# Dense steps of a graph kernel: squares and their row sums on ScalarE, loads of x issued by ScalarE's program

## The chip, the core and the metric

The kernel runs on one core of one Trainium2 chip. A core has TensorE (PE, matrix products), VectorE (DVE), ScalarE (ACT), GpSimd (POOL), SyncE (SP, which here only issues transfers), an on-chip memory SBUF of 128 partitions, the accumulator memory PSUM of 8 banks, and 16 DMA engines that are shared by all issuing programs. The metric is device time in microseconds (us); lower is better.

## The reference, cut to what matters

Two graph layers with residual and layer norm run over x of 50000 rows by 128. There are 12500 edges, sorted by destination. A node without an incoming edge gets nothing from the sums over edges, so for it the whole program is a chain of small dense products:

```
h  = relu(x @ M0 + b0)                  # layer 0, step 1 (embedding and batch norm folded into M0)
h  = relu(h @ M1 + b1)                  # layer 0, step 2
y  = layernorm(x + h)
z  = y + (y @ root + bias1) @ gat_w + gat_bias    # a node that attends only to itself
out = layernorm(z)                      # z / sqrt(mean(z*z) + eps), z made with mean 0
```

Nodes with edges have the same chain with sums over edges by relation in layer 0, the relation means in layer 1 and a softmax over edges in the attention. The kernel computes all 50000 rows by the dense chain, and the rows of the destinations again on the edge path, whose results are scattered over the first ones at the end.

## The kernel before, in words

**Edge path.** The edges are 98 tiles of 128, in 25 groups of four tiles. Layer 0 (`l == 0`), layer 1 (`l == 1`) and layer 2 (`l == 2`) each go through the groups in steps `s`. GpSimd issues one indirect DMA a tile (L561 gathers rows, L577 and L592 fill and read a table of slots, L622 scatters the results). In layer 1 GpSimd issues four gathers and four look-ups a group; it may start them only when layer 0's rows are taken and its table is stored (L600, L601). A step of layer 1 runs, on ScalarE: `transposed` (L966), `deviation` (L1006), one dense step, `nodes` (L977), a second dense step if there is one, `normalize` (L1018, eight ACTIVATEs); on VectorE: `apply_coefficients` (L1280), a dense step, `message_sums` (L1323), `shift` (L1347 to L1351), `residual_rows` (L1360 to L1376). After layer 2 come 26 items of kind "scores": VectorE multiplies and sums gathered rows (L1313, L1314) as each group lands, then the softmax over edges begins (PE L851), which needs all of them.

**Dense path.** 390 tiles of 128 rows are taken in 130 sub-blocks `q` of three tiles (a piece of 128 rows by 128 is left over as number 130). A dense step `k` works on several sub-blocks at once, each at another stage:

```
PE : products for the mean and square (q=k-2, L681, L686), transposes of x (q=k+2, L695), h1 (L704), h2 (L710)
ACT: m2 (L907), sd1 (L913), p2 (L917), xT copy (q=k+2, L923), hT (L929), sd2 (q=k-3, L935), out = Z*rs2 (q=k-4, L941 x3), z2 = Z*Z/D (q=k-2, L948)
DVE: var1 (L1239), zv = row sums of z2 (q=k-3, L1246), rs1 (L1250), Z (L1257 x3), pT (L1265), rs2 (L1272)
SP : load of sub-block q+3 once q is transposed (L375), store of the finished q=k-4 (L388)
```

The order of all this is written out by hand in one list, `ITEMS` (L251 to L270): every engine walks through it in the same order. Layer 0's steps hold two dense steps each, every third step three; four dense steps stand between layers 0 and 1; layer 1's steps hold one each, every sixth step two; two dense steps stand between layers 1 and 2; layer 2 has none; the last 35 are spread over the "scores" items. Engines wait on semaphores for each other's results, and each engine's own program is in order. x is held in three buffers `XB`, z in four buffers `Z`, `z2` and the small statistics `zv`, `sd2`, `rs2` in two each.

Of the kernel before, what the change touches and what calls it, by code (L numbers as in the profile page):

```python
# [6 lines left out]
def gnn_program(nc, x, src, dst, etype, W_emb, b_emb, bases, w_coe, self_loop, bn_gamma, bn_beta,  # L7
# [7 lines left out]
    ALU, ACT, AX = mybir.AluOpType, mybir.ActivationFunctionType, mybir.AxisListType  # L15

    P = 128
    N, D = x.shape
# [24 lines left out]
    NT = N // P  # L43
    SUB = 3
    NSUB = NT // SUB
    assert NSUB * SUB == NT
    SW = SUB * D
    REST = N - NT * P
    RING = 4
    XRING = 3  # L50
# [9 lines left out]
    with ctx:  # L60
# [3 lines left out]
        def sem(name):  # L64
            return ctx.enter_context(nc.semaphore(name))
# [19 lines left out]
        def places(buf, rows, widths):  # L85
            o, a = 0, []
            for w in widths:
# [15 lines left out]
        XB = [sb(f"XB{k}", [P, SW]) for k in range(XRING)]  # L103
        Z = [sb(f"Z{k}", [P, SW]) for k in range(RING)]
        xT3, pT3 = sb("xT3", [P, 3 * SW]), sb("pT3", [P, 3 * SW])
        xT, pT = ([a[:, k * SW:(k + 1) * SW] for k in range(3)] for a in (xT3, pT3))
        hT, p2, z2 = ([sb(f"{n}{k}", [P, SW]) for k in range(2)] for n in ("hT", "p2_", "z2_"))
        small = sb("small", [P, 14 * SUB])
        m2, var1, sd1, rs1, zv, sd2, rs2 = ([small[:, (2 * i + k) * SUB:(2 * i + k + 1) * SUB] for k in range(2)]
                                            for i in range(7))  # L110
# [111 lines left out]
        x_loaded = [sem(f"x_loaded{k}") for k in range(XRING)]  # L222
        out_stored = [sem(f"out_stored{k}") for k in range(RING)]
        x_transposed, xT_copied, h1_made, hT_ready, h2_made = (sem(n) for n in ("x_transposed", "xT_copied", "h1_made", "hT_ready", "h2_made"))
        p_ready, p_squared, q_made, z_ready, z_squared, out_ready = (sem(n) for n in ("p_ready", "p_squared", "q_made", "z_ready", "z_squared", "out_ready"))
        y_mean2, y_variance, y_deviation, y_scale = (sem(n) for n in ("y_mean2", "y_variance", "y_deviation", "y_scale"))
        z_variance, z_deviation, z_scale = (sem(n) for n in ("z_variance", "z_deviation", "z_scale"))

        src_transposed, srcT_ready, dst_transposed, dstT_ready = (sem(n) for n in ("src_transposed", "srcT_ready", "dst_transposed", "dstT_ready"))
        coefs_loaded = [sem(f"coefs_loaded{k}") for k in range(3)]  # L230
# [64 lines left out]
        def sub(k, o):  # L295
            q = k + o
            return (q, q % RING, SUB if q < NSUB else 1) if 0 <= q <= NSUB else None
# [36 lines left out]
        def cut(a, f):  # L334
            return a.rearrange("p (b f) -> p b f", f=f)
# [18 lines left out]
        LOADS = len(LOAD_LIST)  # L354
        LE = T * P - P

        block = ctx.enter_context(nc.Block())

        @block.sync
        def _(sp):  # L360
# [3 lines left out]
            sp.dma_start(ei[0:T - 1, 3 * P:4 * P], dst[1:LE + 1].rearrange("(t e) -> t e", e=P)).then_inc(edges_loaded, 16)  # L364
            sp.dma_start(ei[T - 1:T, 3 * P:3 * P + TAIL - 1], dst[LE + 1:E].unsqueeze(0)).then_inc(edges_loaded, 16)

            xv = x[0:NT * P, :].rearrange("(p j) d -> p (j d)", p=P)
            ov = out[0:NT * P, :].rearrange("(p j) d -> p (j d)", p=P)

            def load_x(q):  # L370
                y = q % XRING
                if q == NSUB:
                    sp.dma_start(XB[y][:, 0:D], x[N - P:N, :]).then_inc(x_loaded[y], 16)
                else:
                    sp.dma_start(XB[y][:, :], xv[:, q * SW:(q + 1) * SW]).then_inc(x_loaded[y], 16)  # L375

            def dense(k):
                if (a := sub(k, 1)) and a[0] + XRING <= NSUB:
                    q, _, _ = a
                    sp.wait_ge(x_transposed, q + 1)  # L380
                    load_x(q + XRING)
                if (a := sub(k, -4)):
                    q, y, _ = a
                    sp.wait_ge(out_ready, q + 1)
                    if q == NSUB:
                        sp.dma_start(out[NT * P:N, :], Z[y][P - REST:P, 0:D]).then_inc(out_stored[y], 16)
                    else:
                        sp.dma_start(ov[:, q * SW:(q + 1) * SW], Z[y][:, :]).then_inc(out_stored[y], 16)  # L388

            for q in range(XRING):  # L390
                load_x(q)
            sp.wait_ge(blocks_zeroed, 1)
            for j in range(PART):
                sp.dma_start(CB[j * R:(j + 1) * R, j * NB:(j + 1) * NB], comp).then_inc(bases_loaded, 16)
# [116 lines left out]
            for g in range(NG[3]):  # L511
                n, t0, w, c = group(3, g)
# [380 lines left out]
        def _(act):  # L893
# [8 lines left out]
            def dense(k):  # L902
# [15 lines left out]
                if (a := sub(k, 2)):  # L918
                    q, y, n = a
                    act.wait_ge(x_transposed, q + 1)  # L920
                    if q >= 3:
                        act.wait_ge(p_ready, q - 2)
                    nc.scalar.activation(xT[q % 3][:, 0:n * D], BK[4][:, 0:n * D], ACT.Identity, bias=b1p[:, 0:1]).then_inc(xT_copied, 1)  # L923
# [5 lines left out]
                    nc.scalar.activation(hT[q % 2][:, 0:n * D], BK[5][:, 0:n * D], ACT.Relu, bias=b0c[:, 0:1]).then_inc(hT_ready, 1)  # L929
                if (a := sub(k, -3)):  # L930
                    q, y, n = a
                    act.wait_ge(z_variance, q + 1)
                    if q >= 2:
                        act.wait_ge(z_scale, q - 1)
                    nc.scalar.activation(sd2[q % 2][:, 0:n], zv[q % 2][:, 0:n], ACT.Sqrt, bias=eps[:, 0:1]).then_inc(z_deviation, 1)  # L935
# [7 lines left out]
                if (a := sub(k, -2)):  # L943
                    q, y, n = a
                    act.wait_ge(z_ready, q + 1)
                    if q >= 2:
                        act.wait_ge(z_variance, q - 1)
                    nc.scalar.activation(z2[q % 2][:, 0:n * D], Z[y][:, 0:n * D], ACT.Square, scale=D ** -0.5).then_inc(z_squared, 1)  # L948

            act.wait_ge(weight_products, 1)  # L950
            nc.scalar.copy(wT[:, :], BK[0][:, 0:2 * D]).then_inc(act_weights, 1)
# [126 lines left out]
        def _(v):  # L1078
# [155 lines left out]
            def dense(k):  # L1234
                a, b, c = sub(k, 0), sub(k, -2), sub(k, -3)
                if b:
# [1 line left out]
                    v.wait_ge(y_mean2, q + 1)  # L1238
                    nc.vector.tensor_tensor(var1[q % 2][:, 0:n], norm_bank(q)[:, SUB * (D + 1):SUB * (D + 1) + n], m2[q % 2][:, 0:n],  # L1239
                                            ALU.subtract).then_inc(y_variance, 1)  # L1240
                if c:
                    q, y, n = c
                    v.wait_ge(z_squared, q + 1)
                    if q >= 2:
                        v.wait_ge(z_deviation, q - 1)
                    nc.vector.tensor_reduce(zv[q % 2][:, 0:n], cut(z2[q % 2][:, 0:n * D], D), AX.X, ALU.add).then_inc(z_variance, 1)  # L1246
                if b:
                    q, y, n = b
                    v.wait_ge(y_deviation, q + 1)
# [325 lines left out]
```

## Time and profile before

| | us |
|---|---|
| median of 3 runs | 1396.19 (1393.38 to 1399.65) |
| profiled execution, its own time | 1402.04 |
| its span from the first instruction to the last | 1400.3 |
| PE busy | 1169.2 (83%) |
| DVE busy | 985.4 (70%) |
| POOL busy | 882.0 (63%) |
| ACT busy | 722.5 (52%) |

Busy time is the sum over the whole span. Which engine sets the pace differs by stage: about 65 to 440 us is layer 0, 480 to 785 us layer 1, 800 to 1075 us layer 2, 1075 to 1212 us the scores, then the softmax and the final rows. "Idle before" in a row is how long the engine stood before that instruction, and `<-` names what released it. ACTIVATEs overlap their neighbours, so on ScalarE the distance from start to start is what one costs.

### The profile page before, as it was taken

How to read it: one execution, taken by the hardware profiler on the slowest of the kernel's cores; microseconds unless marked ns; L12 is line 12 of the kernel's file. 1: busy time of each engine (PE TensorE's matmuls, PEld its weight loads, DVE VectorE, ACT ScalarE, POOL GpSimd, SP SyncE). 2: the span in 40 equal slices, each digit the busy share in tenths (PEclk: the TensorE clock that was granted, in tenths of full speed). 3: DMA queues.
4: the chain of work that ended last, by engine and by line, in shares of the span. 5: the costliest groups of instructions: out<-in, count | busy, mean ns of one | idle time of the engine just before them, and what ended most of it. 6: DMA issues, size and time to landing. Idle time of an engine off the chain costs nothing.

```text
span 1400.3 us, 20378 instructions
## 1 busy us (share of the span) xinstructions
PE 1169.2 (83%) x5824; PEld 780.2 (56%) x5824; DVE 985.4 (70%) x2638; ACT 722.5 (52%) x1980; POOL 882.0 (63%) x811
## 2 busy tenths in 40 slices
PE   0599879999999598998899699999999789449770
PEld 0256646767667465555566455555556567238650
DVE  6977545666666478989889677666774798789760
ACT  0356656767768566767677612222223589414330
POOL 6778777777776777777760377750001777407775
PEclk9799989999999899999999899999999799669995
DMA  6377688777787446667665322221221233113311
GB/s 166 81 262 230 174 151 212 229 233 248 216 201 188 143 135 197 209 199 217 202 194 162 97 62 61 61 58 51 60 51 56 72 113 120 57 36 97 101 64 34
DMA packets 192260, 192.46 MB, mean 137 GB/s; under 512 B 30521, under 2 KB 153311, under 8 KB 191910
## 3 DMA queue, kind: packets, MB, share of 16 engines
q1 hardware_dynamic: 163438, 168.20, 41.4%
q0 software_dynamic: 25184, 21.18, 6.0%
q10 hardware_dynamic: 3528, 1.77, 0.6%
q8 instruction: 49, 0.80, 0.2%
q14 instruction: 61, 0.50, 0.1%
HBM read 142.58 MB, written 66.19 MB: 149 GB/s over the span
## 4 chain that ended last, share of the span: by engine, by line
POOL 52%; PE 21%; issue 17%; DVE 5%; ACT 3%; DMA 1%; POOLq 0%; DVEq 0%; ACTq 0%
POOL G L561 22%; PE BK L755 12%; POOL XD L561 8%; POOL sm_d L577 8%; POOL slot_i L592 7%; POOL out L622 7%; PE BK L745 2%; PE BK L777 2%; PE BK L793 1%; PE BK L734 1%; PE BK L721 1%; DVE EW L1323 1%; PE BK L788 1%; ACT XD L1018 1%; PE BK L763 1%
## 5 line engine op out<-in xcount | busy, mean ns | idle before, releaser
L561 POOL DMA_INDIRECT G<-l_d,slot_i x98 | 102.0, 1041 | 176.4 <-issue 176.4
L763 PE MATMUL BK<-CBM,V 128*128 128x512 f32 (+1 forms) x400 | 184.5, 605 | 0.4 <-DVE CBM L1280 0.4
L755 PE MATMUL BK<-CBM,V 128*128 128x512 f32 (+1 forms) x400 | 173.6, 587 | 0.0
L561 POOL DMA_INDIRECT G<-y_d,slot_i x98 | 114.5, 1168 | 88.0 <-issue 88.0
L1280 DVE TENSOR_TENSOR CBM<-CBM,EW 128x2048 f32<-128x2048 f32 (+1 forms) x50 | 112.5, 2250 | 59.2 <-ACT EW L966 58.9
L1323 DVE TENSOR_TENSOR_SCAN EW<-FLG,EW,BK 128x512 f32<-128x512 uint8 (+1 forms) x98 | 121.7, 1241 | 40.6 <-PE BK L755 25.5
L622 POOL DMA_INDIRECT out<-CBM,lead_i x98 | 100.1, 1022 | 78.5 <-ACT CBM L1069 49.8
L1299 DVE SCALAR_TENSOR_TENSOR CBM<-TYP,EW 128x512 f32<-128x512 uint8 (+1 forms) x200 | 122.9, 676 | 28.4 <-PE BK L755 27.5
L681 PEld LDWEIGHTS BK<-KC,pT 128*128 128x128 f32 x782 | 107.0, 196 | 53.2 <-issue 37.2
L592 POOL DMA_INDIRECT slot_i<-sm_d,src_i x98 | 112.1, 1143 | 34.7 <-issue 29.6
L561 POOL DMA_INDIRECT XD<-in_x,lead_i x98 | 114.9, 1173 | 29.9 <-issue 29.9
L561 POOL DMA_INDIRECT G<-in_x,src_i x98 | 111.1, 1134 | 29.9 <-issue 29.9
L755 PEld LDWEIGHTS BK<-CBM,V 128*128 128x128 f32 x400 | 76.6, 191 | 93.6 <-issue 75.4
L561 POOL DMA_INDIRECT G<-h_d,slot_i x98 | 109.5, 1118 | 29.9 <-issue 29.9
L763 PEld LDWEIGHTS BK<-CBM,V 128*128 128x128 f32 x400 | 76.7, 197 | 92.1 <-issue 90.9
L941 ACT ACTIVATE Z<-Z,small 128x128 f32<-128x128 f32 x391 | 127.3, 392 | 0.0
L681 PE MATMUL BK<-KC,pT 128*128 128x129 f32 x782 | 112.4, 281 | 17.6 <-DVE Z L1257 17.6
L577 POOL DMA_INDIRECT sm_d<-slot_i,lead_i x98 | 107.5, 1097 | 29.9 <-issue 29.9
L977 ACT ACTIVATE EW<-EW,b2c 128x512 f32<-128x512 f32 (+1 forms) x25 | 17.8, 713 | 208.9 <-DVE EW L1323 208.9
L1257 DVE SCALAR_TENSOR_TENSOR Z<-BK,small,bcB 128x128 f32<-128x128 f32 x391 | 113.2, 345 | 14.3 <-DMA out<-Z 9.6
L704 PE MATMUL BK<-xT,M 128*128 128x384 f32 (+1 forms) x262 | 110.2, 503 | 0.1
L1239 DVE TENSOR_TENSOR small<-BK,small 128x3 f32<-128x3 f32 x131 | 20.8, 159 | 126.8 <-ACT small L907 126.6
(316 smaller groups left out, 2645.5 us busy)
## 6 DMA issues: line engine op xcount, KB each, us to landing
CBM<-cb_d SPq DMA_DIRECT2D x48, 1024.0 KB, 6.7
XB<-in_x SPq DMA_DIRECT2D x130, 192.0 KB
out<-Z SPq DMA_DIRECT2D x130, 192.0 KB, 2.0
xs_d<-G SPq DMA_DIRECT2D x24, 256.0 KB
hT_d<-EW SPq DMA_DIRECT2D x24, 256.0 KB
h_d<-EW SPq DMA_DIRECT2D x24, 256.0 KB
EW<-hT_d SPq DMA_DIRECT2D x24, 256.0 KB, 4.2
EW<-xs_d SPq DMA_DIRECT2D x24, 256.0 KB, 7.0
```

The source lines that it names most:

```text
L561: g_.indirect_dma_start(out=to[:, t, :], out_offset=None, in_=table, in_offset=bass.IndirectOffsetOnAxis(ap=idx[:, t:t + 1], axis=0), boun ...
L577: g_.indirect_dma_start(out=sm_d, out_offset=bass.IndirectOffsetOnAxis(ap=lead_i[:, t:t + 1], axis=0), in_=iota_i[:, t:t + 1], in_offset=None,
L592: g_.indirect_dma_start(out=slot_i[:, t:t + 1], out_offset=None, in_=sm_d, in_offset=bass.IndirectOffsetOnAxis(ap=src_i[:, t:t + 1], axis= ...
L622: g_.indirect_dma_start(out=out, out_offset=bass.IndirectOffsetOnAxis(ap=lead_i[:, t0 + t:t0 + t + 1], axis=0), in_=OT[g % 4][:, t * D:(t ...
L681: nc.tensor.matmul(bank[:, t * (D + 1):(t + 1) * (D + 1)], pT[q % 3][:, t * D:(t + 1) * D], KC[:, :], start=True, stop=True)
L755: last = nc.tensor.matmul(u, V[2][:, r * D:(r + 1) * D], TYPED[q % 3][:, r % B * 512:r % B * 512 + c], start=False, stop=(r == R - 1))
L763: last = nc.tensor.matmul(u, V[l][:, b * D:(b + 1) * D], cb[:, b, :], start=False, stop=(b == B - 1))
L941: last = nc.scalar.activation(o, o, ACT.Copy, scale=rs2[q % 2][:, t:t + 1])
L1257: last = nc.vector.scalar_tensor_tensor(out=Z[y][:, t * D:(t + 1) * D], in0=norm_bank(q)[:, t * (D + 1):t * (D + 1) + D], scalar=rs1[q % 2 ...
L1280: nc.vector.tensor_tensor(cb, cb, bc_mid(XT[n % 2][:, 0:c], B), ALU.mult).then_inc(coefs_applied, 1)
L1299: nc.vector.scalar_tensor_tensor(out=TYPED[q % 3][:, r % B * 512:r % B * 512 + c], in0=TYP[g % 2][:, 0:c], scalar=float(r), in1=HM[:, 0:c] ...
L1323: nc.vector.tensor_tensor_scan(SUM[n % 2][:, 0:c], FLG[:, t0 * P:t0 * P + c], source, first, ALU.mult, ALU.add).then_inc(sums_ready, 1)
```

## The change

ScalarE makes three Squares of 128 by 128 for a sub-block in place of one of 128 by 384, and each gives its row sum through `accum_out` into a column of `zv`. VectorE's reduction at L1246 and its semaphore `z_variance` go; the Sqrt at L935 waits for `z_squared` instead. The function that issues a load of x is moved out of SP's program so that either program can call it: SP still issues the first three, ScalarE all later ones, between its wait for the transposes of sub-block `q` and its copy of them, L923. SP's wait for the transposes goes.

```diff
-        z_variance, z_deviation, z_scale = (sem(n) for n in ("z_variance", "z_deviation", "z_scale"))
+        z_deviation, z_scale = sem("z_deviation"), sem("z_scale")
...
+        def load_x(eng, q):
+            y = q % XRING
+            if q == NSUB:
+                eng.dma_start(XB[y][:, 0:D], x[N - P:N, :]).then_inc(x_loaded[y], 16)
+            else:
+                eng.dma_start(XB[y][:, :], x[0:NT * P, :].rearrange("(p j) d -> p (j d)", p=P)[:, q * SW:(q + 1) * SW]
+                              ).then_inc(x_loaded[y], 16)
...
             def dense(k):                                  # SP
-                if (a := sub(k, 1)) and a[0] + XRING <= NSUB:
-                    q, _, _ = a
-                    sp.wait_ge(x_transposed, q + 1)
-                    load_x(q + XRING)
                 if (a := sub(k, -4)):
...
             for q in range(XRING):
-                load_x(q)
+                load_x(sp, q)
...
                 if (a := sub(k, 2)):                       # ACT
                     q, y, n = a
                     act.wait_ge(x_transposed, q + 1)
+                    if q + XRING <= NSUB:
+                        load_x(act, q + XRING)
...
                 if (a := sub(k, -3)):
                     q, y, n = a
-                    act.wait_ge(z_variance, q + 1)
+                    act.wait_ge(z_squared, q + 1)
...
                 if (a := sub(k, -2)):
                     q, y, n = a
                     act.wait_ge(z_ready, q + 1)
-                    if q >= 2:
-                        act.wait_ge(z_variance, q - 1)
-                    nc.scalar.activation(z2[q % 2][:, 0:n * D], Z[y][:, 0:n * D], ACT.Square, scale=D ** -0.5).then_inc(z_squared, 1)
+                    for t in range(n):
+                        o = slice(t * D, (t + 1) * D)
+                        last = nc.scalar.activation(z2[q % 2][:, o], Z[y][:, o], ACT.Square, scale=D ** -0.5, accum_out=zv[q % 2][:, t:t + 1])
+                    last.then_inc(z_squared, 1)
...
-                if c:                                      # DVE
-                    q, y, n = c
-                    v.wait_ge(z_squared, q + 1)
-                    if q >= 2:
-                        v.wait_ge(z_deviation, q - 1)
-                    nc.vector.tensor_reduce(zv[q % 2][:, 0:n], cut(z2[q % 2][:, 0:n * D], D), AX.X, ALU.add).then_inc(z_variance, 1)
```

## Rows read from the trace of the kernel before

**Rows 1.** The page, part 4: shares of the chain that ended last, by engine.
```profile
POOL 52%; PE 21%; issue 17%; DVE 5%; ACT 3%; DMA 1%; POOLq 0%; DVEq 0%; ACTq 0%
```
**Rows 2.** Table by stretch (layer 0, 1, 1's end, scores): length, then busy time per engine.
```profile
225.00:440.00 215.00, 213.11 (x1136) 144.56 (x1136) 136.31 (x326) 151.72 (x424) 168.71 (x152) 0.99 0.77 220
...
480.00:690.00 210.00, 187.22 (x867) 116.93 (x868) 169.37 (x541) 138.33 (x379) 165.78 (x146) 0.95 0.63 191
690.00:790.00 100.00, 88.55 (x442) 58.58 (x441) 83.05 (x296) 80.40 (x227) 32.73 (x31) 0.97 0.56 169
...
1075.00:1212.00 137.00, 108.06 (x606) 83.73 (x604) 109.81 (x342) 103.17 (x329) 102.02 (x98) 0.89 0.32 99
```
**Rows 3.** Groups of instructions by line and shape: busy us, mean ns, idle before.
```profile
L1246 DVE TENSOR_REDUCE small<-z 128x3 f32<-128x384 f32 x130 | 71.4, 550 | 0.0
...
L948 ACT ACTIVATE z<-Z 128x384 f32<-128x384 f32 x130 | 66.7, 513 | 0.0
...
L907 ACT ACTIVATE small<-BK 128x3 f32<-128x3 f32 x130 | 21.4, 165 | 68.0 <-PE BK L686 67.9
```
**Rows 4.** Line L948 alone: duration in ns, least, median and largest.
```profile
L948 ACT ACTIVATE z<-Z x131: 292/513/521, 88.6 to 1208.0; 128x384 f32<-128x384 f32 x130, 128x128 f32<-128x128 f32 x1
```
**Rows 5.** Timeline at the start: a load issued by ScalarE's program (start, length, us).
```profile
22.43 0.46 ACTq L900 DMA_DIRECT2D CBM<-in_L_gnn_bn_var  x1
```
**Rows 6.** Line L375 alone, the loads issued by SP: duration in ns.
```profile
L375 SPq DMA_DIRECT2D XB<-in_x x130: 328/452/2088, 7.2 to 1182.8; - x130
```
**Rows 7.** Timeline of ScalarE in the scores: one dense step (start, length, us).
```profile
1141.38 0.16 ACT L907 ACTIVATE small<-BK 128x3 f32<-128x3 f32 x1
...
1144.43 0.52 ACT L948 ACTIVATE z<-Z 128x384 f32<-128x384 f32 x1
1144.84 0.16 ACT L907 ACTIVATE small<-BK 128x3 f32<-128x3 f32 x1
```
**Rows 8.** Table by stretch of line L948 alone, scores: its busy time and count.
```profile
1124.00:1206.00 82.00, 12.32 (x24) 0.95 0.35 109
```
**Rows 9.** Table by stretch of line L941 (three a dense step), end of layer 1.
```profile
706.00:786.00 80.00, 10.64 (x33) 0.98 0.52 157
```
**Rows 10.** Timeline: waits of ScalarE and VectorE in the scores.
```profile
1090.49 0.30 ACT L913 ACTIVATE small<-small,eps 128x3 f32<-128x3 f32 x1 [6.89 <-DVE small L1239]
...
1209.19 0.69 DVE L1313 TENSOR_TENSOR EW<-G,attS 128x512 f32<-128x512 f32 x1 [1.75 <-DMA G<-l_d,slot_i]
...
1212.47 0.42 DVE L1313 TENSOR_TENSOR EW<-G,attS 128x256 f32<-128x256 f32 x1 [1.16 <-DMA G<-l_d,slot_i]
```
**Rows 11.** Timeline of one step of layer 1 after GpSimd's gathers are through.
```profile
725.33 2.29 DVE L1280 TENSOR_TENSOR CBM<-CBM,EW 128x2048 f32<-128x2048 f32 x1 [0.28 <-ACT EW L966]
...
731.02 0.72 ACT L977 ACTIVATE EW<-EW,b1p 128x512 f32<-128x512 f32 x1 [0.17 <-DVE EW L1323]
...
735.39 2.29 DVE L1280 TENSOR_TENSOR CBM<-CBM,EW 128x2048 f32<-128x2048 f32 x1
```
**Rows 12.** Timeline of layer 0, after a step with three dense steps.
```profile
331.15 0.60 ACT L985 ACTIVATE G<-BK 128x512 f32<-128x512 f32 x1 [3.31 <-PE BK L777]
```
**Rows 13.** Timeline between layers 0 and 1: ScalarE, GpSimd and TensorE.
```profile
451.74 0.35 ACT L995 COPY EW<-BK 128x256 f32<-128x256 f32 x1
...
464.44 1.00 POOL L561 DMA_INDIRECT G<-h_d,slot_i  x1 [0.30 <-issue]
...
487.76 1.12 PE L721 MATMUL BK<-ident,G 128*128 128x128 f32 x4 [12.77 <-DMA G<-h_d,slot_i]
```
**Rows 14.** DMA issues: line engine, count, KB each, median us to landing.
```profile
y_d<-XD SPq DMA_DIRECT2D x24, 256.0 KB, 2.6
```
**Rows 15.** Timeline of layer 0: VectorE's L1280 and the long transfer of GpSimd beside it.
```profile
310.71 2.29 DVE L1280 TENSOR_TENSOR CBM<-CBM,EW 128x2048 f32<-128x2048 f32 x1 [1.65 <-ACT EW L966]
...
311.22 2.65 POOL L561 DMA_INDIRECT XD<-in_x,lead_i  x1 [0.30 <-issue]
```
**Rows 16.** Table by stretch, eight us of the scores; the granted clock is third from last.
```profile
1092.00:1100.00 8.00, 7.96 (x33) 6.61 (x34) 3.99 (x12) 5.02 (x16) 6.17 (x7) 0.55 0.26 81
```

More of the change, by code:

```diff
@@ L365, in _ @@
             sp.dma_start(ei[T - 1:T, 3 * P:3 * P + TAIL - 1], dst[LE + 1:E].unsqueeze(0)).then_inc(edges_loaded, 16)
-            xv = x[0:NT * P, :].rearrange("(p j) d -> p (j d)", p=P)
             ov = out[0:NT * P, :].rearrange("(p j) d -> p (j d)", p=P)
[L370 to L375, printed above, removed]
             def dense(k):
-                if (a := sub(k, 1)) and a[0] + XRING <= NSUB:
-                    q, _, _ = a
-                    sp.wait_ge(x_transposed, q + 1)
-                    load_x(q + XRING)
                 if (a := sub(k, -4)):
```

## The prediction

> **What bounds the kernel now.** I read the chain of waits first. GpSimd's indirect transfers hold half of it, TensorE a fifth, ScalarE 3% [rows 1]. Then the table by stretch, because the chain's shares mix stages. The busy sum is not what an ACTIVATE costs, so the timeline comes last, to see who is late inside each stage.
>
> In layer 0 TensorE is busy 213.1 of 215 us, ScalarE 151.7 [rows 2]. In layer 1 up to 690 us GpSimd is busy 165.8 of 210 us with 146 transfers and stands 0.30 us between them, 44 us more, so it sets the pace to the end of that stretch. From 690 to 790 GpSimd has finished and the step is a ring of VectorE and ScalarE: two L1280 in succession start 725.33 and 735.39, 10.06 us apart, and in between ScalarE waits for VectorE's scan only 0.17 us, at L977 [rows 11]. In the scores GpSimd again works without a pause, but ScalarE is right beside it: a dense step takes it 1144.84 - 1141.38 = 3.46 us from L907 to L907 [rows 7], and 24 of the 35 dense steps stand between 1124 and 1206 us [rows 8], that is 82 / 24 = 3.42 us each. ScalarE is therefore saturated for the last two thirds of that stage, although the chain names GpSimd for it. The reader should see that the engine which the change relieves, VectorE, is nowhere the one that is late inside a dense step, and that the one it loads is close to late in two stages.
>
> **The change part by part.** I call d what ScalarE's dense step gets longer by.
>
> *Taken from VectorE:* 130 reductions of 550 ns, 71.4 us [rows 3]. In each step VectorE then waits on a Sqrt of ScalarE anyway (L1250 behind L913, L1272 behind L935), and in the ring of layer 1 the scan L1323 is 0.17 us ahead or behind ScalarE, not 0.55. With ScalarE made longer nothing of it reaches the end. I cost it at 0; were d zero, the most it could give is those 0.17 us a step of the ring, 1 to 2 us in all.
>
> *Added to ScalarE, the Squares:* one of 128x384 costs 1144.84 - 1144.43 = 0.41 us from start to start, with a duration of 0.52 [rows 7], so neighbours overlap by 0.11. One of 128x128 is the last sub-block's, 0.292 us [rows 4], so about 0.19 from start to start; three are 0.58. That is +0.17 us.
>
> *The sums themselves:* the trace of before has no ACTIVATE with a sum output. The lower bound is 0 (the sum is taken as elements pass and leaves with the last one; it can't shorten an ACTIVATE, so not below 0). The upper bound is a further small ACTIVATE each that overlaps nothing, 0.292 us, 3 x 0.29 = 0.88. The nearest row is L907, the smallest instruction that ScalarE runs here, 0.165 us [rows 3]; I take that, 3 x 0.165 = 0.50.
> By the Trainium skill (VectorE: DVE Perf Modes, section "Two Vector instructions with no wait between them") a VectorE op that writes its accumulator out is two instructions, the second a read of the accumulator. No run here shows whether ScalarE does the same; if it does, the 0.50 is the better end and not the 0.
>
> *The load's issue, moved to ScalarE:* 127 loads of x, each 0.46 us when ScalarE's program issues one [rows 5], 0.45 on SP, at most 2.09 [rows 6]. It stands between L917 and L923. Its wait, for the transposes, is one that L923 has already. Below: 0, if the issue runs while L917, 0.5 us long, still executes. Above: 0.46, if ScalarE starts nothing new meanwhile; and the long ones (16 of the 127 took over 0.6 us, the largest 2.09 [rows 6]) would hold up everything queued behind them, the copy L923, hT, both Sqrts and the stores' scale L941. As the issue is as long as the ACTIVATE ahead of it, I take the lower third, 0.13 us.
> The Trainium skill (Perfetto Trace Analysis, "DVE / Act Engine Instruction" under "Per-engine timelines") has an ACTIVATE pushed into a wait queue so that the sequencer is free for the next one. By that rule the issue costs nothing while ACTIVATEs are queued, and d would be 0.67; by the row taken in full, d is 1.13. The trace of before can't say which.
>
> Together d = 0.17 + 0.50 + 0.13 = 0.80 us; between 0.17 and 0.17 + 0.88 + 0.46 = 1.5 us.
>
> *Taken from SP:* its waits for TensorE and the issues. SP is otherwise waiting for ScalarE's outputs. x arrives about 2 us earlier (ScalarE passes L923 that long before its last L941). No dense step on the path waits for x, so 0.
>
> Now by stage.
> - Layer 0, 63 dense steps: each makes ScalarE 0.8 us later, 1.6 a step, 2.4 where there are three. ScalarE waits 3.31 us for TensorE even after three dense steps [rows 12]; so the work fits. Inside a bunch of three TensorE may wait for p2, up to some 0.5 us, nine times, 4 us. The cover is at its end: GpSimd starts the gathers of h at 464.44 without having waited, and the table it needs was copied at 451.74 + 0.35 [rows 13] and landed about 2.6 us later [rows 14], 9.7 us before. Needed are 4 us and the last dense steps' 3 x 0.8. So 0; with d at 1.5 some 10 us come through.
> - Between and the start of layer 1: ten dense steps in a row on ScalarE, +8 us. TensorE stands 12.77 us for the second group's gather [rows 13]; hidden.
> - Layer 1 to 690: at GpSimd's pace, 8 transfers a group of 1.0 + 0.3 us and one or two long ones, some 11.4 us a group, against a ring of 10.06 (+0.6) and about 14 (+1.6) for the sixth. Six groups: 68.4 against 5 x 10.7 + 15.6 = 69. Just equal; I add 1 us.
> - Layer 1 from 706 to 786: 33 / 3 = 11 dense steps on ScalarE's path [rows 9]. 11 x 0.8 = 8.8, less six times the 0.17 us of waiting = 1.0: +7.8 us.
> - Layer 2 has no dense step: 0.
> - Scores: before 1124 ScalarE has waits to give, 6.89 us at one alone [rows 10]. The 24 dense steps after it: 24 x 0.8 = 19.2. At the end VectorE waits 1.75 and 1.16 us for the last gathers [rows 10], which the later dense steps use up: 19.2 - 2.9 = +16.3 us.
> - Softmax and final rows hold no dense step: 0.
>
> Sum: 1 + 7.8 + 16.3 = +25 us. The profiled execution took 1402.04, 1.8 us more than its span of 1400.3, and is 5.9 us above the median; I take the difference to the median: 1396.2 + 25 = 1421 us.
>
> **The rivals.**
> 1. *Cheap sums, hidden issues (d = 0.17 to 0.35).* For: the least of the two bounds above; ScalarE's program has queued work at that place. Then layer 1's end gives 11 x 0.25 - 1 = 2 us and the scores 24 x 0.25 - 2.9 = 3: 1401 us. Against: three sums can't all leave free if a small instruction costs 0.165.
> 2. *Dear sums and open issues (d = 1.5).* Scores 24 x 1.5 - 2.9 = 33; layer 1's end 15.5; before it 20 dense steps at 1.33 go past GpSimd's pace by some 11; layer 0 lets 3 to 10 through: +65, 1461 us. For: issues of up to 2.1 us among them [rows 6]. Against: overlap is seen between all ACTIVATEs.
> 3. *Faster: VectorE's release reaches GpSimd.* Place: layer 1 up to 690, where GpSimd's transfers set the pace and 146 take 165.8 us, 20 us above 1.0 each [rows 2]. If long ones come from VectorE's use of SBUF, its share falls with the reduction: 0.55 of 2.29 + 0.55, a fifth, 4 us; with x arriving earlier perhaps 2 more. It decides only while d is under 0.2, since above that ScalarE takes the ring. 1390 us. Against: the long ones begin inside L1280 and end with it, as the one of 2.65 us from 311.22 does [rows 15].
> 4. *The clock.* In the scores the granted clock was 0.55 between 1092 and 1100, and TensorE was busy 7.96 of those 8 us [rows 16]. If ScalarE's longer step lets TensorE stand more, its work of 108.06 / 35 = 3.1 us a dense step [rows 2] grows at 1.2 GHz to nearly 6 and becomes the bound. For a third of the 24 steps that is 8 x (6 - 4.3) = 14 us more: 1435. Against: the waits would be short, one a step.
>
> **How the numbers follow.** Forecast (d from 0.5 to 1.1, 1411 to 1436 us) 0.50; rival 1 0.18; rival 2 with all between 1.1 and 1.5 0.15; rival 3 0.06; rival 4 0.11. Half a per cent, 7 us, is about what a measurement can tell here. Slower by more: all of the forecast, rivals 2 and 4, and little of rival 1 (0.02): 0.78. The same: the rest of rival 1, 0.16. Faster: rival 3, 0.06. The range reaches from rival 1's side at 1399 to rival 2's middle at 1449.
>
> **What would show it.** Right: in the scores ScalarE's L907 to L907 goes from 3.46 to about 4.3 us, with no idle in between, and GpSimd ends its gathers well before the softmax starts; L1280 to L1280 late in layer 1 goes to about 10.7; layer 0's step stays at its length and GpSimd starts the gathers of h without waiting; layer 2 unchanged. Wrong: a step of 3.5 us would say that sums and issues are free (rival 1); a gap at each issue on ScalarE would size that term; a shorter transfer on GpSimd would speak for rival 3; a granted clock of half over longer stretches of the scores for rival 4. The forecast falls as a whole if VectorE, not ScalarE, is what TensorE and the stores wait for after the change.

## The result and the profile after

The changed kernel takes 1413.06 us (median of 4 runs, 1410.19 to 1415.68), the kernel before 1395.63 (4 runs, 1393.38 to 1399.65): a ratio of 1.0121, 95% interval 1.009 to 1.0152, about 17 us slower. The forecast was 1421 us, slower. The sign held, and the time lies inside the range. The terms of the sum did not hold: ScalarE's extra time a dense step was put at twice what it is, and layer 0 was put at zero where it is about a third of the loss. Part of the agreement is luck, since these two errors have opposite signs.

The profiled execution after took 1410.19 us with a span of 1408.5. That of before (1402.04) was a high one of its kind, so the two traces differ by less than the medians do. Line numbers of the changed kernel are a few lower than those of the kernel before: L946 is its Square (L948 before), L1273 its L1280, L1332 its L1339. First ScalarE's groups by shape (line, operation, tiles, count | busy us, mean ns | idle before):

```profile
L946 ACT ACTIVATE z<-Z 128x128 f32<-128x128 f32 x391 | 115.1, 299 | 8.4 <-DVE Z L1250 8.4
L946 ACT ACTIVATION_READ_ACCUMULATOR z<-Z 128x1 f32 x391 | 75.1, 192 | 0.0
```

Each Square with a sum is two instructions, the Square and a read of the accumulator of 192 ns. ScalarE's timeline in the scores, the same place as [rows 7] (start, length, us):

```profile
1140.25 0.30 ACT L946 ACTIVATE z<-Z 128x128 f32<-128x128 f32 x1
1140.45 0.19 ACT L946 ACTIVATION_READ_ACCUMULATOR z<-Z 128x1 f32 x1
1140.54 0.30 ACT L946 ACTIVATE z<-Z 128x128 f32<-128x128 f32 x1
...
1141.12 0.16 ACT L903 ACTIVATE small<-BK 128x3 f32<-128x3 f32 x1
1141.51 0.30 ACT L909 ACTIVATE small<-small,eps 128x3 f32<-128x3 f32 x1 [0.23 <-DVE small L1238]
1141.52 0.33 ACTq L362 DMA_DIRECT2D XB<-in_x  x1
1141.71 0.51 ACT L913 ACTIVATE p<-pT 128x384 f32<-128x384 f32 x1
...
1144.99 0.16 ACT L903 ACTIVATE small<-BK 128x3 f32<-128x3 f32 x1
```

Two things are to be seen. A pair takes 0.29 us from start to start, three 0.87, where the one Square took 0.41. And the load of x, L362, is issued beside L909, before L913 has begun, behind which it is written: ScalarE's program had run ahead of its ACTIVATEs, and L913 starts 0.20 us after L909, with the issue still under way. The dense step is 1144.99 - 1141.12 = 3.87 us long, 0.41 more than the 3.46 of [rows 7].

The table by stretch, against [rows 2] (length, then PE, PEld, DVE, ACT, POOL busy, granted clock, DMA share, GB/s):

```profile
225.00:440.00 215.00, 215.00 (x1142) 144.97 (x1140) 124.31 (x290) 168.02 (x602) 170.53 (x147) 1.00 0.81 222
480.00:690.00 210.00, 182.43 (x841) 114.44 (x842) 158.72 (x509) 145.01 (x481) 166.43 (x144) 0.94 0.63 189
...
1075.00:1212.00 137.00, 109.03 (x619) 84.58 (x618) 91.91 (x284) 109.02 (x446) 98.40 (x97) 0.93 0.31 92
```

In layer 0 GpSimd needs 170.5 us for 147 transfers where 168.7 made 152 [rows 2]: the first sign of the term that the forecast lacked. The clock in the scores is 0.93 after 0.89.

Where the time goes is read from four marks: GpSimd's first gather of h, of y and of l (the starts of layers 1 and 2 and of the scores), and TensorE's first product of the softmax. Before (the first mark is in [rows 13]):

```profile
788.22 1.00 POOL L561 DMA_INDIRECT G<-y_d,slot_i  x1 [58.42 <-issue]
1079.15 1.00 POOL L561 DMA_INDIRECT G<-l_d,slot_i  x1 [146.87 <-issue]
1213.40 1.09 PE L851 MATMUL BK<-ident,V 128*98 128x128 f32 x4 [8.70 <-DVE V L1314]
```

After:

```profile
467.78 1.00 POOL L557 DMA_INDIRECT G<-h_d,slot_i  x1 [0.31 <-issue]
793.40 0.99 POOL L557 DMA_INDIRECT G<-y_d,slot_i  x1 [58.06 <-issue]
1084.34 0.99 POOL L557 DMA_INDIRECT G<-l_d,slot_i  x1 [148.67 <-issue]
1223.30 1.09 PE L847 MATMUL BK<-ident,V 128*98 128x128 f32 x4 [4.92 <-DVE V L1307]
```

To 464.44 came 3.3 us, to 788.22 5.2, to 1079.15 the same 5.2 (layer 2 is unchanged), to 1213.40 9.9. One profiled execution scatters by some us, so the same marks of the experiments' traces are used below as well. Six kernels without sums before the scores have the h mark at 458.4 to 466.8 (mean 462.7) and h to y at 319.8 to 325.2 us (mean 322.9). Four with them have h at 465.4 to 468.8 (mean 467.6) and h to y at 325.6 to 329.7 (326.8). From l to the softmax eight kernels without sums there need 133.0 to 136.6 us (134.8), the four with them 138.0 to 139.0 (138.3). That is +4.9, +3.9 and +3.5, together about 12 of the 14 to 17 us that the medians differ by.

### The profile page after: what moved, and what is told of

It is laid out like the page before. It is cut to its first block, busy times and chain, and to the rows that moved or that the text cites. A ratio compares the mean times of both kernels' runs of the same rounds, so it can differ in the third digit from the quotient of the medians.

```text
span 1408.5 us, 20515 instructions
## 1 busy us (share of the span) xinstructions
PE 1174.1 (83%) x5824; PEld 783.7 (56%) x5824; DVE 936.8 (67%) x2507; ACT 778.5 (55%) x2631; POOL 881.3 (63%) x811
## 4 chain that ended last, share of the span: by engine, by line
POOL 41%; PE 22%; issue 14%; ACT 12%; DVE 7%; DMA 2%; ACTq 0%; POOLq 0%; DVEq 0%
POOL G L557 13%; PE BK L751 12%; POOL XD L557 8%; POOL sm_d L573 8%; POOL out L618 7%; POOL slot_i L588 5%; ACT Z L939 2%; ACT z L946 2%; PE BK L741 2%; PE BK L773 2%; DVE CBM L1273 1%; PE BK L789 1%; ACT xT L921 1%; ACT XD L1017 1%; ACT G L1017 1%
## 5 line engine op out<-in xcount | busy, mean ns | idle before, releaser
L1273 DVE TENSOR_TENSOR CBM<-CBM,EW 128x2048 f32<-128x2048 f32 (+1 forms) x50 | 112.4, 2249 | 73.3 <-ACT EW L965 71.8
L557 POOL DMA_INDIRECT G<-h_d,slot_i x98 | 116.1, 1185 | 29.9 <-issue 29.9
L976 ACT ACTIVATE EW<-EW,b2c 128x512 f32<-128x512 f32 (+1 forms) x25 | 17.8, 713 | 208.9 <-DVE EW L1316 208.9
L573 POOL DMA_INDIRECT sm_d<-slot_i,lead_i x98 | 112.3, 1146 | 29.8 <-issue 29.8
L588 POOL DMA_INDIRECT slot_i<-sm_d,src_i x98 | 107.7, 1099 | 34.3 <-issue 29.2
L946 ACT ACTIVATE z<-Z 128x128 f32<-128x128 f32 x391 | 115.1, 299 | 8.4 <-DVE Z L1250 8.4
L682 PE MATMUL BK<-KC,p 128*128 128x1 f32 x782 | 100.8, 244 | 21.1 <-ACT p L913 21.1
```

The source lines that it names most:

```text
L557: g_.indirect_dma_start(out=to[:, t, :], out_offset=None, in_=table, in_offset=bass.IndirectOffsetOnAxis(ap=idx[:, t:t + 1], axis=0), boun ...
L573: g_.indirect_dma_start(out=sm_d, out_offset=bass.IndirectOffsetOnAxis(ap=lead_i[:, t:t + 1], axis=0), in_=iota_i[:, t:t + 1], in_offset=None,
L588: g_.indirect_dma_start(out=slot_i[:, t:t + 1], out_offset=None, in_=sm_d, in_offset=bass.IndirectOffsetOnAxis(ap=src_i[:, t:t + 1], axis= ...
L946: last = nc.scalar.activation(z2[q % 2][:, o], Z[y][:, o], ACT.Square, scale=D ** -0.5, accum_out=zv[q % 2][:, t:t + 1])
L1273: nc.vector.tensor_tensor(cb, cb, bc_mid(XT[n % 2][:, 0:c], B), ALU.mult).then_inc(coefs_applied, 1)
```

## The experiments

Three sets of runs, each with the kernel before timed in it: 1399.96 us in the first (23 runs), 1402.16 in the second (31), 1398.33 in the third (12). Ratios are to those. A difference in us that follows a ratio is worked out from the ratio; the difference of the two medians can be up to 1.6 us off it. All edits are to the kernel before, except where said.

**The parts alone.** *Sums only*: the three Squares with `accum_out`, no reduction on VectorE, the loads left with SP.

> The sums are ScalarE's, as in the changed kernel, but all loads of x are issued by SP again. Theory (the sums' own ScalarE time, 0.88 instead of 0.41 us a dense step, is the whole cost): +10 to +17 us against the kernel before, the same as the changed kernel within 3 us. Rival (part of the +17 us is the loads' place: the changed kernel's trace shows only some 10 us more ScalarE delay by stage): +8 to +11 us here, and +5 or more for the loads alone.

Measured 1414.09 us, ratio 1.0098 (1.008 to 1.0115). *Loads only*: SP's `dense` loses its load, ScalarE gets it, the one Square and VectorE's reduction stay.

> Only the loads of x are moved to ScalarE's program; one Square of 128x384 and VectorE's reduction as before. Theory: 0 us (within 2), since an issue takes 0.33 us beside an ACTIVATE that is executing and the distance L913 to L921 stayed 0.41 us. Rival: +5 us or more, by issues that hold ScalarE or by transfers that collide with GpSimd's.

Measured 1398.92, ratio 0.9992 (0.9979 to 1.0005). The loads cost nothing; the sums are the whole loss, as far as these intervals tell (the changed kernel's is 1.009 to 1.0152). The issues of the loads in the changed kernel (line L362 alone, duration in ns least, median, largest) are also shorter than those by SP [rows 6], and none is long:

```profile
L362 ACTq DMA_DIRECT2D XB<-in_x x127: 334/334/387, 70.1 to 1191.8; - x127
```

*Three Squares without sums*, VectorE reduces as before:

```diff
-nc.scalar.activation(z2[q % 2][:, 0:n * D], Z[y][:, 0:n * D], ACT.Square, scale=D ** -0.5).then_inc(z_squared, 1)
+for t in range(n):
+    o = slice(t * D, (t + 1) * D)
+    last = nc.scalar.activation(z2[q % 2][:, o], Z[y][:, o], ACT.Square, scale=D ** -0.5)
+last.then_inc(z_squared, 1)
```

> The kernel before with three Squares of 128x128 in place of one of 128x384, without sums; VectorE reduces as before. ScalarE's dense step should grow by 3 x 0.20 - 0.41 = 0.18 us. Theory (price is per us of ScalarE where it is the late engine): scores 24 x 0.18 less the 2.9 us of waits at the end, ring of layer 1 hidden by 0.27: +1 to +3 us. Rival (the reduction's departure from VectorE is what kept the change cheap): +5 us or more, because here VectorE keeps its work.

Measured 1400.97, ratio 1.0005 (0.9991 to 1.0019). Its timeline in the scores:

```profile
1141.38 0.70 ACT L950 ACTIVATE z<-Z 128x128 f32<-128x128 f32 x3
1141.98 0.16 ACT L907 ACTIVATE small<-BK 128x3 f32<-128x3 f32 x1
...
1145.57 0.15 ACT L907 ACTIVATE small<-BK 128x3 f32<-128x3 f32 x1
```

Three Squares are 0.60 from start to start, the dense step 3.59 us, 0.13 over before; the sums are the other 0.28 of the 0.41, 0.09 each. The first 0.13 us a step cost no measurable time, so the loss isn't in proportion to ScalarE's time.

*The changed kernel with VectorE's reduction kept*, into a tile that nobody reads (ScalarE waits for it before it overwrites `z2`, as in the kernel before):

> The changed kernel with VectorE's reduction of z2 kept, its result going to a tile that nothing reads. Theory (VectorE's release is worth nothing): the changed kernel's time, +15 to +19 us against the kernel before. Rival (the release gave back part of the cost, as VectorE reaches L1238 or L1250 earlier): +20 us or more.

Measured 1412.48, ratio 1.0081 (1.0064 to 1.0097), no slower than the changed kernel; its interval overlaps that of *sums only*. In layer 1's ring it shows L1280 to L1280 10.25 us apart (729.93 and 740.18), the same as the changed kernel's below. VectorE's 71 us [rows 3] are worth nothing measurable here.

**The stages alone.** `summed_on_act(q)` picks the sub-blocks whose sums ScalarE makes; the others keep one Square and VectorE's reduction:

```diff
+                    if summed_on_act(q):
+                        for t in range(n):
+                            o = slice(t * D, (t + 1) * D)
+                            last = nc.scalar.activation(z2[q % 2][:, o], Z[y][:, o], ACT.Square, scale=D ** -0.5, accum_out=zv[q % 2][:, t:t + 1])
+                        last.then_inc(z_squared, 1)
+                    else:
                         nc.scalar.activation(z2[q % 2][:, 0:n * D], Z[y][:, 0:n * D], ACT.Square, scale=D ** -0.5).then_inc(z_squared, 1)
...
-                if c:
+                if c and not summed_on_act(c[0]):      # VectorE's reduction
```

> The kernel before, with the three Squares and their sums on ScalarE only for the sub-blocks whose squares fall into the scores stage; all others keep one Square and VectorE's reduction, and SP loads x. Theory (the loss is ScalarE's own time wherever ScalarE is the late engine): 24 dense steps x 0.41 us = 9.8, less what the wait for the last gathers still hides (1 to 3 us): +7 to +9 us, ratio 1.005 to 1.0065, layer 1's marks unmoved. Rival A (the loss is made in layer 1 and only carried on): +0 to +3 us. Rival B (it is all made in the scores): +12 to +14 us.

Measured 1404.08, ratio 1.0025 (1.0003 to 1.0048), +3.5 us where +7 to +9 was expected.

> The kernel before, with the three Squares and their sums on ScalarE only for the sub-blocks before the scores stage. Theory: +0.2 to +0.5 us a dense step in layer 1 after GpSimd's gathers are through and little before it, +4 to +6 us, ratio 1.003 to 1.0045; the scores' dense step stays at 3.46 us. The two halves should add up to the 14 us of the full one. Rival A (loss carried on from layer 1): +11 to +14. Rival B (all in the scores): 0 to +2.

Measured 1411.82, ratio 1.0064 (1.0042 to 1.0087), +9 us. The halves add up to the 12 to 14 us of the whole, but the shares are the other way round from what I expected (7 to 9 and 4 to 6): some two thirds of the loss is made before the scores. Nine is too much for layer 1's end, and the h mark is on average 5 us late in the kernels with sums. After a wait of 9 to 10 us at the very start, GpSimd waits only once on the way there, for its own table: 2.4 to 5.8 us in the six kernels without sums there (mean 4.7) and 2.9 to 7.2 in the four with them (mean 4.8). Its rows show 0.30 us before all other transfers; so the transfers themselves must be longer. Here is one step of layer 0, GpSimd and VectorE, in the kernel before:

```profile
396.62 2.29 DVE L1280 TENSOR_TENSOR CBM<-CBM,EW 128x2048 f32<-128x2048 f32 x1 [1.65 <-ACT EW L966]
397.04 2.73 POOL L577 DMA_INDIRECT sm_d<-slot_i,lead_i  x1 [0.30 <-issue]
399.40 1.28 DVE L1323 TENSOR_TENSOR_SCAN EW<-FLG,EW,BK 128x512 f32<-128x512 uint8 x1 [0.48 <-PE BK L763]
400.08 0.98 POOL L577 DMA_INDIRECT sm_d<-slot_i,lead_i  x1 [0.30 <-issue]
400.59 0.67 DVE L1339 SCALAR_TENSOR_TENSOR EW<-FLG,EW 128x512 f32<-128x512 uint8 x1
401.36 0.98 POOL L577 DMA_INDIRECT sm_d<-slot_i,lead_i  x1 [0.31 <-issue]
```

and after:

```profile
398.62 2.29 DVE L1273 TENSOR_TENSOR CBM<-CBM,EW 128x2048 f32<-128x2048 f32 x1 [2.11 <-ACT EW L965]
399.54 2.23 POOL L573 DMA_INDIRECT sm_d<-slot_i,lead_i  x1 [0.30 <-issue]
400.83 1.27 DVE L1316 TENSOR_TENSOR_SCAN EW<-FLG,EW,BK 128x512 f32<-128x512 uint8 x1
402.02 0.67 DVE L1332 SCALAR_TENSOR_TENSOR EW<-FLG,EW 128x512 f32<-128x512 uint8 x1
402.07 1.47 POOL L573 DMA_INDIRECT sm_d<-slot_i,lead_i  x1 [0.30 <-issue]
```

A transfer that begins inside L1280 (L1273) ends 0.86 us after it: 399.54 + 2.23 = 401.77, L1273 ends at 400.91. The one that begins 0.05 us inside L1332 does the same, 403.54 after 402.69 (0.85), and takes 1.47 us in place of 0.98. Before, the transfer at 400.08 began half a microsecond ahead of L1339 and was not touched. What moved them together: ScalarE's copy for L1273 comes later (VectorE waits 2.11 us for it, not 1.65), TensorE is then ready for the scan, which follows at once, and L1332 meets the transfer. Counted in GpSimd's timeline up to the first gather of h, transfers of over 1.3 us are 27 to 32 in the six kernels without sums there and 42 to 47 in the four with them. What these take beyond 1.0 us each adds up to 38.1 us (mean of six, 35.5 to 41.8) and 42.9 (mean of four, 41.3 to 44.2): +4.8, about the delay of the mark.

Over the 22 steps of layer 0 with a full L1280 this meeting is no accident. GpSimd's transfers start 1.29 us apart, L1280 lasts 2.29, so it holds one in 21 or 22 of the 22 steps in every one of these kernels. The held one ends 0.86 us after L1280, and the next begins 0.30 us later, 1.16 to 1.21 us after L1280's end, before and after alike. What the change moves is L1339 (L1332): it begins 1.18 us or more behind L1280 in 21 of 22 steps before, 1.68 us in most, and 1.11 us behind it in 19 of 22 after, just ahead of that next transfer. So L1339 holds a transfer in 1 of 22 steps before and in 19 of 22 after; in 2 or 3 steps in most other kernels without sums in layer 0, and in 16 to 19 in the others with them. *Three Squares without sums*, whose step grew by only 0.13 us, lies between with 7. The next two runs tested layer 0 by itself.

> The kernel before, with the three Squares and their sums on ScalarE only for the sub-blocks whose squares fall before the first step of layer 1 (layer 0 and the four dense steps after it). Theory (GpSimd's transfers are lengthened in layer 0: ScalarE's longer dense step brings VectorE's work to other moments, and more of GpSimd's transfers begin while a VectorE instruction runs): long transfers (over 1.3 us) before the first gather of h go from 27 to 32 without sums to 40 to 47, that gather starts at 465 to 469 us where it was 458 to 467, and the time rises by 3 to 6 us. Rival (layer 0 hides ScalarE's time and the late start was chance): as many long transfers as before and within 1.5 us of the kernel before.

Measured 1405.54, ratio 1.0059 (1.0042 to 1.0076), +8 us, more than the 3 to 6 expected; 44 long transfers and the h mark at 466.92, both as expected. The mark is 4.2 us behind the mean of 462.7, so some 4 of the 8 us are not placed by it.

> The kernel before, with the three Squares and their sums on ScalarE only for the sub-blocks of layer 1 and of the two dense steps after it. Theory: the steps after GpSimd's gathers get some 0.2 to 0.4 us longer each, 11 dense steps: +3 to +5 us; the first gather of h starts as before. Rival (the loss before the scores is all layer 1's): +7 to +10 us.

Measured 1405.51, ratio 1.0044 (1.0027 to 1.0061), +6 us where 3 to 5 was expected; 29 long transfers, the h mark at 463.45, but 328.9 us from h to y. GpSimd's groups up to 445 us tell the two apart, the first with sums in layer 0, the second without (count | busy us, mean ns):

```profile
L585 POOL DMA_INDIRECT sm_d<-slot_i,lead_i x96 | 108.7, 1132 | 29.3 <-issue 29.3
```

```profile
L586 POOL DMA_INDIRECT sm_d<-slot_i,lead_i x98 | 107.5, 1097 | 29.9 <-issue 29.9
```

So layer 0 loses time, through GpSimd. The three stages alone give 8 + 6 + 3.5 = 18 us, each with 2.5 to 3 us to either side; whole, 14 to 17. The sizes by stage are no finer than that: layers 0 and 1 alone give 8 + 6, together (*sums before the scores*) 9 (6 to 12).

**ScalarE's order.** If ScalarE's idle 1.4 us ahead of m2 in layer 1's ring could take the output scaling, its step would shorten:

```diff
+                if (a := sub(k, -4)):          # moved ahead of m2 (L907), from behind sd2 (L935)
+                    q, y, n = a
+                    act.wait_ge(z_scale, q + 1)
+                    for t in range(n):
+                        o = Z[y][:, t * D:(t + 1) * D]
+                        last = nc.scalar.activation(o, o, ACT.Copy, scale=rs2[q % 2][:, t:t + 1])
+                    last.then_inc(out_ready, 1)
```

> The kernel before, with ScalarE's output scaling of sub-block k-4 (three ACTIVATEs, 1.2 us) moved to the head of its dense step, ahead of m2. If ScalarE there waits for TensorE's m2 input anyway in the ring of layer 1 (1.4 us stand between its arrival and L907), the ring gets up to 1.2 us shorter for each of 11 dense steps, and output leaves earlier: -5 to -13 us, ratio 0.991 to 0.997. In the scores, where ScalarE has no idle, nothing changes. Rival: the wait is only moved, since m2 and p2 then come later for TensorE and VectorE and with them the next input: 0 to +5 us.

Measured 1404.76, ratio 1.0016 (0.9995 to 1.0037), where 5 to 13 us faster was expected. The ring did not move:

```profile
721.09 2.29 DVE L1280 TENSOR_TENSOR CBM<-CBM,EW 128x2048 f32<-128x2048 f32 x1 [0.27 <-ACT EW L966]
...
726.78 0.72 ACT L977 ACTIVATE EW<-EW,b1p 128x512 f32<-128x512 f32 x1 [1.04 <-DVE EW L1323]
...
731.14 2.29 DVE L1280 TENSOR_TENSOR CBM<-CBM,EW 128x2048 f32<-128x2048 f32 x1
```

L1280 to L1280 is 10.05 us as before and ScalarE now waits 1.04 us for the scan, not 0.17 [rows 11]: in this half of the ring VectorE and ScalarE had ended within 0.2 us of each other, and a gain of ScalarE alone is lost.

> As scale_first, with the loads of x issued by ScalarE's program too (the sums stay on VectorE). The loads alone measured 0 us on the kernel before; theory: the same as scale_first within 2 us. Rival: with the scaling at the head the issue stands behind a shorter queue of ACTIVATEs and its 0.33 us show, 127 x up to 0.33 where ScalarE is late: 35 x 0.33 = +11 us against scale_first.

Measured 1403.08, ratio 1.0 (0.9984 to 1.0017): the loads are free in this order too.

**The other side of the mechanism.** If a transfer of GpSimd waits for the VectorE instruction that it begins in, shorter instructions must make the kernel faster. The product with the coefficients, L1280, is cut by blocks of its tile:

```diff
-                nc.vector.tensor_tensor(cb, cb, bc_mid(XT[n % 2][:, 0:c], B), ALU.mult).then_inc(coefs_applied, 1)
+                for b in range(0, B, 2):      # in the second kernel one block at a time
+                    last = nc.vector.tensor_tensor(cb[:, b:b + 2], cb[:, b:b + 2], bc_mid(XT[n % 2][:, 0:c], 2), ALU.mult)
+                last.then_inc(coefs_applied, 1)
```

> The kernel before, with VectorE's multiplication by the coefficients (L1280, 128x2048, 2.29 us) made in two halves of 128x1024. A transfer of GpSimd that begins inside it ends 0.86 us after it; in the kernel before some 22 such ones in layer 1 and as many in layer 0 cost 25 us each stage. Theory: a half is 1.22 us, so a transfer waits for the half at most; the extra of each long one is roughly halved: 10 to 12 us less in each of the two stages that GpSimd leads, 5 to 20 us faster in all (ratio 0.986 to 0.997). Rival A: the port is not given away between two VectorE instructions that follow each other at once: 0 to +3 us (50 x 0.15 more on VectorE). Rival B: GpSimd gets faster but TensorE and VectorE set the pace next: -1 to -4.

Measured 1378.93 us (1378.26 to 1380.17), ratio 0.9866 (0.9849 to 0.9884), 19 us faster. GpSimd and VectorE in layer 0:

```profile
393.36 2.36 DVE L1281 TENSOR_TENSOR CBM<-CBM,EW 128x1024 f32<-128x1024 f32 x2 [1.65 <-ACT EW L966]
...
393.99 1.45 POOL L577 DMA_INDIRECT sm_d<-slot_i,lead_i  x1 [0.31 <-issue]
395.75 0.98 POOL L577 DMA_INDIRECT sm_d<-slot_i,lead_i  x1 [0.30 <-issue]
```

and VectorE's group of the halves:

```profile
L1281 DVE TENSOR_TENSOR CBM<-CBM,EW 128x1024 f32<-128x1024 f32 x96 | 113.3, 1222 | 49.5 <-ACT EW L966 49.4
```

The first half lasts from 393.36 to 394.58, the second to 395.72. The transfer that begins in the first ends at 395.44, 0.86 us after it and before the second one ends: it gets through between two instructions that follow each other at once. All 35 held transfers of this trace that began in a first half do this. What the long transfers take beyond 1.0 us falls from 39.2 to 20.4 us up to the h mark. There is more to be had there than the mark shows, since GpSimd now stands before its first gather of h:

```profile
451.72 0.99 POOL L561 DMA_INDIRECT G<-h_d,slot_i  x1 [7.28 <-issue]
```

> As split_two, in four quarters of 128x512 (some 0.65 us each). Theory: a transfer waits for a quarter at most: the extra falls to about a quarter, 5 us more gained in each stage than by halves, less 48 x 0.3 us on VectorE where it sets the pace (6 steps of layer 1: 2 us): faster than the halves by 2 to 6 us. Rival A: slower than before by 2 to 5 us.

Measured 1374.41 us (1371.6 to 1378.15), ratio 0.9842 (0.9825 to 0.9858), some 22 to 24 us faster than before; the changed kernel, in its own set of runs, took 39 us more. The marks of y and l are at 758.27 and 1047.60 us, and GpSimd stands 10.48 us before the first gather of h. This is the fastest kernel here; it was not combined with anything else.

## Why the prediction was right, and where its terms were off

*The mechanism.* The prediction said that the engine relieved is nowhere late and that the engine loaded is. In the scores and at layer 1's end this is so: shown by *sums only* (the whole loss), the kept reduction (no difference) and the dense step in the scores, longer by ScalarE's own time. In layer 0 it is neither of the two engines but GpSimd that loses the time.

*The number, and luck.* The forecast's own band was d from 0.5 to 1.1 us, for 1411 to 1436 us. The measured d is 0.41, nearer to rival 1 (0.17 to 0.35), and with it the prediction's form gives 24 x 0.41 - 2.9 for the scores and 11 x 0.41 - 1.0 for layer 1's end, +10.4 us or 1407. That 1413 lies within the band of the forecast is luck: a term of layer 0 that the sum didn't have made up for a part of the d that it had too much.

*The Squares.* +0.17 us forecast, +0.19 in *three Squares* from start to start, +0.13 of it in the step, since the wait for VectorE's var1 became 0.05 shorter. Right in size.

*The sums.* 0.50 us forecast by the row of a small ACTIVATE, 3 x 0.165; 0.28 measured. The read is a further instruction of 0.19 us, but it starts 0.20 us into the Square and overlaps both neighbours, and adds 0.09. The error was to take a busy duration as a cost, where the prediction itself says that the busy sum is not what an ACTIVATE costs. By the Trainium skill (VectorE: DVE Perf Modes, section "Two Vector instructions with no wait between them") a VectorE op that writes out its accumulator is two instructions; the trace shows the same on ScalarE, with the overlap.

*The load's issue.* 0.13 us forecast, 0 measured (*loads only*, and the issue's place in the timeline). The engine's program issued it ahead of ACTIVATEs that had not begun. The Trainium skill (Perfetto Trace Analysis, "DVE / Act Engine Instruction" under "Per-engine timelines") has ACTIVATEs pushed into a queue behind which the sequencer is free; the trace agrees, with the issue at 1141.52 and L913, written ahead of it, at 1141.71. So d was 0.41 us a step in the scores, not 0.80, and the step 3.87 us, not 4.3.

*Scores.* +16.3 us forecast, +3.4 to +4.7 measured. With the true d the sum would have been 24 x 0.41 = 9.8, less 2.9. The rest of the miss is in the cover, the time that GpSimd's last gathers hide: the dense work's last Square moved by 8 us against the l mark (from 128.9 us behind it to 137.1), but the softmax by 4.7, so about 3.5 us of it lay behind GpSimd's last gather and its landing; and the eight traces without sums there differ by 3.6 us among themselves, so the split is not finer than that.

*Layer 1.* +1 while GpSimd gathers and +7.8 after it forecast. Measured, from the first gather of h to the last +0.4 us (265.9 against 265.5, means of the same four and six traces), from the last to the first gather of y +3.5 (61.0 against 57.4). One of the four, the kept reduction, has 65.4 there; the other three have 59.0 to 60.4, which is +2.1. The prediction also had GpSimd finished at 690 us, though [rows 2] show 31 transfers after it: its last gather of h begins at 728.8. The ring keeps its own length from 715 us on all the same. Two L1273 late in the layer, to be read against [rows 11]:

```profile
728.26 2.29 DVE L1273 TENSOR_TENSOR CBM<-CBM,EW 128x2048 f32<-128x2048 f32 x1 [0.46 <-ACT EW L965]
738.51 2.29 DVE L1273 TENSOR_TENSOR CBM<-CBM,EW 128x2048 f32<-128x2048 f32 x1 [0.47 <-ACT EW L965]
```

10.25 us apart where it was 10.06. The Squares and sums add 0.46 here (nothing is saved at var1), less the 0.17 us that ScalarE waited for the scan [rows 11], less 0.10 because L976, which no longer waits, overlaps the instruction ahead of it: 0.19. With these two numbers the forecast's own form gives 11 x 0.46 - 6 x 0.27 = 3.4, near the 2.1 to 3.5 of the marks: here d and the slack were off. L1280 to L1280 was forecast at 10.7.

*Layer 0.* 0 forecast, +4.9 by the marks, +8 (6 to 11) by *sums in layer 0*. This is the step that failed. It asked whether ScalarE's work still fits under TensorE's and how long the table lay ready before GpSimd needed it, 9.7 us [rows 13], and both were right: GpSimd still starts the gathers of h without waiting. But GpSimd sets a pace of its own here: its 152 transfers and the 0.30 us ahead of each fill 168.7 + 45.6 = 214.3 of the 215 us of [rows 2], and its own transfers got longer. The rival of VectorE's release named this very meeting of L1280 and GpSimd's transfers [rows 15], though the transfer there ends 0.87 us after L1280 and not with it, and counted it only as a share of VectorE's time. The reduction had no share in it, as the trace of before shows: of 34 transfers that begin inside L1246 none takes over 1.05 us. One of them (start, length):

```profile
247.19 0.55 DVE L1246 TENSOR_REDUCE small<-z 128x3 f32<-128x384 f32 x1
247.31 1.00 POOL L561 DMA_INDIRECT G<-in_x,src_i  x1 [0.30 <-issue]
```

So its departure could give GpSimd nothing. What counts is which VectorE instruction a transfer begins in: L1280 holds one a step in either kernel, and the shift brought L1339 in front of the next.

*The clock.* The rival of the clock did not come: the granted clock in the scores was 0.93, before 0.89.

What stays open: how the loss divides finely between the stages, some 4 of the 8 us of *sums in layer 0* among it, and what holds GpSimd before the first gather of h in the two kernels with the product cut, where its own transfers no longer set the pace.

## What to carry to other kernels

Where GpSimd issues a long run of indirect transfers and sets the pace, the length of each VectorE instruction beside it that reads two tiles of SBUF is a cost: cut the long ones into pieces, and look for transfers that end the same time after a VectorE instruction. An offload to ScalarE is priced by its distance from start to start, and then by where ScalarE is late; a wait that it still has is slack at every step. An engine that has nothing to do with an edit can lose time through it, so each stage's marks are to be compared, not only the engines named in the diff.

## What the hardware showed

- A sum output on ScalarE is a separate instruction of 192 ns, which adds 0.09 us behind a Square of 128x128 (0.29 us from start to start with it, 0.20 without, in the scores).
- The issue of a load by ScalarE's program cost its ACTIVATEs nothing measurable (ratio 0.9992, 0.9979 to 1.0005, for 127 of them), and was shorter (median 0.334 us) than by SP (0.452 [rows 6]).
- An indirect transfer of GpSimd that begins within a VectorE instruction whose two tiles are both in SBUF ends 0.86 us after that instruction; undisturbed it takes 0.98. Of those 0.98 us it thus had done only 0.12. Over all traces 548 of the 558 transfers that began within a TENSOR_TENSOR of 128x2048 were held; the other ten had begun in its first 0.05 us. Within other instructions none took over 1.05 us: 329 that began in L1246, which reads one tile, and, where one of the tiles is in PSUM, 1101 in L1257, 595 in L1265 and 813 in the scan L1323 (lines of the kernel before).
- The Trainium skill (SBUF — State Buffer, section "Who interferes with whom") has the port pair that VectorE and GpSimd share as an exclusive lock held for a whole instruction, for which a VectorE instruction with two SBUF inputs contends; the trace agrees with both. That section also has a probe in which `tensor_copy` stalled transfers and `tensor_tensor` did not; here TENSOR_TENSOR did, as counted above, and the measurement decides.
- The hold ends between two VectorE instructions in direct succession: 35 transfers in the kernel with halves and 31 in the one with quarters began in a piece that another followed at once, and all ended 0.85 to 0.91 us after the piece that they began in.
